# First layer's graph steps woven into the source count and the rank, three per four scan units after that

### What is the reference?

```python
h = relu(layer_norm(x))
proj = (h @ gat_w.T).reshape(n, 4, 64)
e = leaky_relu(s_src[src] + s_tgt[tgt], 0.2)              # an edge's four scores
agg = segment_sum(proj[src] * softmax_over_target(e), tgt)  # the graph steps
deg = segment_sum(ones, src)                              # the count of sources
perm = argsort(deg + deg_noise, stable=True)              # the rank
y = mamba(h[perm])      # in-projection, conv, dt, B, C; h = dA*h + dBx; y = h @ C
...                     # gate, feed-forward, norms
x = x + layer_0;  x = x + layer_1   # layer_1: a second graph attention
```

### What does the change do?

The class of the graph steps, its tiles and its semaphores move ahead of the count. Four steps then run in the fill of the count, 60 in its loop (each with two blocks of the count), 3 while the keys are stored, and 49 in the rank, one per block. The scan keeps 336 steps: of each four units the second (n % 4 == 1) has none. The scan's inner loop over the states is written out. The rank compares each block on VectorE with itself and the blocks behind it alone, and TensorE adds up the columns of that comparison for the later blocks; the scatter moves into the same stage. `wrow` has two buffers instead of four. Since the graph's accumulators and turned matrices keep three PSUM banks throughout, the projections run on five banks instead of eight: x and z share one pair, the two halves of the transpose one bank, and several SBUF tiles are shared.

```diff
+HISTS = ET // HB
+LOOP_C = (HISTS - 4) // 8
+KEYED = 4 + 4 * LOOP_C
+RANKED = KEYED + 3
+MAIN = RANKED + NT
+UNITS = 2 * S
+PER = (STEPS - MAIN) // NTT
+turn_of = lambda n: n * 3 % 4 < 3
...
+        wrow = sb("wrow", [P, 2, KT, ROW], F32, scan_ctx)
...
+        psAcc = ps("psAcc", [P, 2, 512], F32, scan_ctx)
+        psS = ps("psS", [P, 1024], BF16, scan_ctx)
...
+            def act_step(self, act, j, u):
+                self.weights(act, j, u % 2)
+                self.stage_idx(act, j + 4, u % 4)
+                self.prepare(act, j, u)
+
+
+            def pe_step(self, pe, j, u):
+                self.sum_edges(pe, j - 1, (u + 3) % 4, 0, 2)
+                self.turn(pe, j + 2, (u + 2) % 4)
+                self.sum_edges(pe, j - 1, (u + 3) % 4, 2)
+                self.target_scores(pe, j + 2, u % 2)
+
+
+            def dve_step(self, dve, j, u, quad, first=None, second=None, third=None):
+                tile = self.tile_of(dve, j - 2)
+                self.scores_start(dve, j + 1, (u + 1) % 2, (u + 1) % 4, quad)
+                if first:
+                    first()
+                self.scores_add(dve, j + 1, (u + 1) % 2)
+                self.evacuate(dve, j - 2, u % 2, tile)
+                self.scores_leaky(dve, j + 1, (u + 1) % 2)
+                if second:
+                    second()
+                self.scores_max(dve, j + 1, (u + 1) % 2)
+                if third:
+                    third()
+                self.weigh(dve, j, u % 4)
...
+                        def hot_low(b, u):
+                            dve.wait_ge(hist_done, ONE + b)
+                            dve.tensor_tensor(oh_lo[:, u, :, :], iota_t[:, :, :],
+                                              lo[:, dyn(b * HB, HB)].unsqueeze(1).to_broadcast([P, P, HB]), ALU.is_equal)
+
+                        def hot_high(b, u):
+                            dve.tensor_tensor(oh_hi[:, u, :, :], iota_t[:, 0:NT, :],
+                                              hi[:, dyn(b * HB, HB)].unsqueeze(1).to_broadcast([P, NT, HB]), ALU.is_equal
+                                              ).then_inc(oh_ready, 1)
...
-                        with dve.Fori(0, ET // HB // 2) as i:
-                            for u in range(2):
-                                b = 2 * i + u
-
-                                dve.wait_ge(hist_done, ONE + 2 * i + u)
-                                dve.tensor_tensor(oh_lo[:, u, :, :], iota_t[:, :, :],
-                                                  lo[:, dyn(b * HB, HB)].unsqueeze(1).to_broadcast([P, P, HB]), ALU.is_equal)
-                                dve.tensor_tensor(oh_hi[:, u, :, :], iota_t[:, 0:NT, :],
-                                                  hi[:, dyn(b * HB, HB)].unsqueeze(1).to_broadcast([P, NT, HB]), ALU.is_equal
-                                                  ).then_inc(oh_ready, 1)
...
+                        with dve.Fori(1, LOOP_C + 1) as q:
+                            for u in range(4):
+                                b = q * 8 - 4 + 2 * u
+                                gat.dve_step(dve, q * 4 + u, u, q + (u + 1) // 4, lambda: hot_low(b, 0), lambda: hot_high(b, 0),
+                                             lambda: both(b + 1, 1))
...
+                        def count(b, u):
+                            pe.wait_ge(oh_ready, ONE + b + 1)
+                            for t in range(HB):
+                                ins = pe.matmul(psH[:, 0:NT], oh_lo[:, u, :, t], oh_hi[:, u, :, t],
+                                                start=False, stop=False, skip_group_check=True)
+                            ins.then_inc(hist_done, 1)
...
+                        with pe.Fori(1, LOOP_C + 1) as q:
+                            for u in range(4):
+                                gat.pe_step(pe, q * 4 + u, u)
+                                for k in range(2):
+                                    count(q * 8 - 4 + 2 * u + k, k)
...
+                        for a in range(NT):
+                            gat.gather(pool, RANKED + 4 + a, (RANKED + a) % 4)
+                            if a % G == 0 and a >= G:
+                                scatter(a // G - 1)
+                        scatter(NG - 1)
...
-                                dve.tensor_scalar(less[:, :], keys[:, dyn(i * P, NP)], key[:, dyn(i, 1)], 0.0, ALU.is_lt,
-                                                  ALU.add, accum_out=rk[:, 0, dyn(i, 1)]).then_inc(ranked, 1)
...
-                    def _(act):
-                        act.wait_ge(keys_loaded, ONE + 16)
-                        with act.Fori(NT - ACT_TILES, NT) as i:
-                            act.activation(sign[:, :], keys[:, dyn(i * P, NP)], ACT.Sign, bias=key[:, dyn(i, 1)], scale=-1.0
...
+                        def compare(a):
+                            dve.wait_ge(col_done, ONE + a)
+                            dve.tensor_scalar(less[:, a % 2, a * P:NP], keys[:, a * P:NP], key[:, a:a + 1], 0.0, ALU.is_lt,
+                                              ALU.add, accum_out=rk[:, 0, a:a + 1]).then_inc(less_ready, 1)
+
+                        def ties(a):
+                            link(dve.scalar_tensor_tensor(tie[:, :], keys[:, a * P:(a + 1) * P], key[:, a:a + 1], tri[:, :],
+                                                          ALU.is_equal, ALU.mult, accum_out=rk[:, 1, a:a + 1]))
...
+                        def ranks(g):
+                            at = slice(g * G, (g + 1) * G)
+                            dve.wait_ge(less_ready, ONE + (g + 1) * G)
+                            link(dve.tensor_tensor(rk[:, 0, at], rk[:, 0, at], rk[:, 1, at], ALU.add))
+                            link(dve.scalar_tensor_tensor(rk[:, 0, at], iota[:, at], float(P), rk[:, 0, at], ALU.mult, ALU.add))
+
+                            dve.wait_ge(col_done, ONE + (g + 1) * G)
+                            dve.tensor_tensor(rank[:, at], rk[:, 0, at], psR[:, at], ALU.subtract).then_inc(rank_out, 1)
...
+                        for a in range(NT):
+                            j = RANKED + a
+                            gat.dve_step(dve, j, j % 4, (j + 1) // 4, lambda: compare(a), lambda: ties(a))
+                            if a % G == G - 1:
+                                ranks(a // G)
...
+                        for a in range(NT):
+                            j = RANKED + a
+                            gat.pe_step(pe, j, j % 4)
+
+                            pe.wait_ge(less_ready, ONE + a + 1)
+                            pe.wait_ge(rank_out, ONE + (a + 1) // G)
+                            for b in range(a + 1, NT):
+                                ins = pe.matmul(psR[:, b:b + 1], less[:, a % 2, b * P:(b + 1) * P], ones_b[:, :],
+                                                start=False, stop=False, skip_group_check=True)
+                            if a < NT - 1:
+                                ins.then_inc(col_done, 1)
...
-            psT = ps("psT", [P, 2, 512], F32, c)
-            psX = ps("psX", [P, 4, 512], F32, c)
+
+            wa, dtv = dtx, xd
+            psT = ps("psT", [P, 512], F32, c)
+            psX = ps("psX", [P, 2, 512], F32, c)
...
+                    def split_x(t):
+                        act.wait_ge(m["x_done"], ONE + t + 1)
+                        act.wait_ge(m["carry"], ONE + t)
+                        act.copy(xp[:, :, 3:3 + T], psX[:, 0:2, 0:T]).then_inc(m["xp_ready"], 1)
+
+                    def split_z(t):
+                        act.wait_ge(m["z_done"], ONE + t + 1)
+                        if t >= 1:
+                            act.wait_ge(m["sz_ready"], ONE + t)
+                            act.wait_ge(m["st_sz"], ONE + 16 * t)
+                        act.copy(zh[:, :, :], psX[:, 0:2, 0:T]).then_inc(m["zh_ready"], 1)
+                        act.activation(sz[:, :, :], psX[:, 0:2, 0:T], ACT.Tanh).then_inc(m["thz_ready"], 1)
...
-                    def split_xz(t):
-                        act.wait_ge(m["xz_done"], ONE + t + 1)
-                        act.copy(xp[:, t % 2, :, 3:3 + T], psX[:, 0:2, 0:T]).then_inc(m["xp_ready"], 1)
-                        act.copy(zh[:, t % 2, :, :], psX[:, 2:4, 0:T]).then_inc(m["zh_ready"], 1)
-                        act.activation(thz[:, t % 2, :, :], psX[:, 2:4, 0:T], ACT.Tanh).then_inc(m["thz_ready"], 1)
...
-                            split_xz(t + 1)
+                            split_x(t + 1)
+                            split_z(t + 1)
+                        if t >= 1:
+                            act.wait_ge(m["st_dt"], ONE + 16 * t)
...
-                        if t + 1 < NTT:
-                            conv(t + 1, 1)
                         dve.wait_ge(m["exp_ready"], ONE + t + 1)
+                        if t >= 1:
+                            dve.wait_ge(m["st_dtx"], ONE + 16 * t)
...
+                    def project(t, part):
+                        pe.wait_ge(m["xsT_copied"], ONE + 2 * t + 2)
+                        if part == 1:
```

(189 more changed lines are left out.)

800 lines of the change are left out of this document (401 added, 399 removed).

### What did one profiled run look like?

How to read it: one execution, slowest core, us unless ns; L and a number is a source line. 1 busy time by engine, 2 the same in 40 slices (tenths; PEclk the granted TensorE clock), 3 DMA queues, 4 the chain that set the end, 5 groups by cost and what they waited for, 6 DMA issues and landing times. The chain is left out here.

```text
span 6229.3 us, 114645 instructions
## 1 busy us (share of the span) xinstructions
PE 4229.5 (68%) x20568; PEld 2679.0 (43%) x20569; DVE 3830.1 (61%) x9319; ACT 2644.3 (42%) x6554; POOL 3433.2 (55%) x3545
## 2 busy tenths in 40 slices
PE   4650375788788888888887476646776667767674
PEld 3540132454444444444544365524444444444442
DVE  4879465788888888888886477743333333333334
ACT  3029445777777777777774355510000000000000
POOL 0001102777777777777774111037777777777774
PEclk8555677999999999999998788867667776777766
DMA  4011233444444444444434211133333333333334
GB/s 129 19 51 34 77 104 127 116 110 121 121 121 120 121 120 120 121 121 121 120 108 122 86 48 44 39 91 106 107 106 106 106 106 106 106 106 106 106 106 144
DMA packets 292938, 630.67 MB, mean 101 GB/s; under 512 B 65889, under 2 KB 176750, under 8 KB 292751
## 3 DMA queue, kind: packets, MB, share of 16 engines
q0 software_dynamic: 170032, 475.60, 28.0%
q1 hardware_dynamic: 122847, 154.43, 7.6%
HBM read 552.39 MB, written 77.40 MB: 101 GB/s over the span
## 5 line engine op out<-in xcount | busy, mean ns | idle before, releaser
L1038 POOL DMA_INDIRECT ring<-row_d,idx_stage x1812 | 1760.8, 972 | 896.6 <-issue 495.7
L2018 POOL DMA_INDIRECT ring<-row_d,idx_stage x1612 | 1528.7, 948 | 651.5 <-issue 490.1
L2103 PE MATMUL psAcc<-ring,sel 128*128 x3424 | 1417.0, 560 | 637.9 <-SPq L2049 515.5
L2103 PEld LDWEIGHTS psAcc<-ring,sel 128*128 128x128 f32 x3424 | 839.7, 269 | 1214.9 <-issue 1086.8
L2083 DVE TENSOR_TENSOR acc<-acc,psAcc 128x260 f32 x856 | 364.2, 426 | 1288.5 <-PE psAcc L2103 1262.2
L1148 PE MATMUL psAcc<-wrow,sel 128*128 128x260 f32 x3616 | 1006.8, 401 | 0.5 <-DVE wrow L1135 0.5
L2030 ACT COPY idx_stage<-src_tbl 128x2 uint32 (+1 forms) x806 | 154.2, 192 | 1882.3 <-SPq L2054 1851.4
L1148 PEld LDWEIGHTS psAcc<-wrow,sel 128*128 128x128 f32 x3616 | 631.9, 192 | 235.9 <-DVE wrow L1135 144.6
L1135 DVE TENSOR_TENSOR wrow<-ring,psW 128x780 f32<-128x780 f32 (+2 forms) x900 | 622.6, 692 | 1.0 <-ACT psW L1128 1.0
L1356 PE MATMUL psY<-hc,ident 128*128 128x448 f32 x896 | 463.1, 599 | 224.0 <-DVE hc L1301 223.5
L1048 ACT ACTIVATE square<-iota_b,dst_tbl 128x128 bf16<-128x128 bf16 x1820 | 580.9, 392 | 0.0
(11 more groups left out here) (333 smaller groups left out, 5945.0 us busy)
## 6 DMA issues: line engine op xcount, KB each, us to landing
ring<-row_d,idx_stage POOLq DMA_INDIRECT x3424
xg<-in_x SPq DMA_DIRECT2D x14, 896.0 KB, 7.4
row_d<-rg SPq DMA_DIRECT2D x7, 924.0 KB, 5.0
row_d<-acc SPq DMA_DIRECT2D x7, 910.0 KB
h_d<-hg SPq DMA_DIRECT2D x7, 896.0 KB, 8.9
keys<-key_d SPq DMA_DIRECT2D x1, 6272.0 KB, 18.3
xs<-hs_d SPq DMA_DIRECT2D x14, 448.0 KB, 5.1
sz_d<-sz SPq DMA_DIRECT2D x14, 448.0 KB
```

Source lines behind the costliest of these rows:

```text
L1038: pool.indirect_dma_start(ring[:, u, t, :], None, row0_d, bass.IndirectOffsetOnAxis(idx_stage[:, u, t:t + 1], 0)).then_inc(gathered[u], 16)
L2018: pool.indirect_dma_start(ring1[:, u, t, :], None, row1_d, bass.IndirectOffsetOnAxis(idx1[:, u, t:t + 1], 0)).then_inc(gathered1[u], 16)
L2103: ins = pe.matmul(psAcc[:, p, 0:ROW], sel1[:, p, t, :], ring1[:, dyn(chunk % SLOTS1, 1), t, :].rearrange("p a r -> p (a r)"), start=(t == ...
```

### How fast was the old version?

| | us |
|---|---|
| median of three runs (6223.46 to 6227.82) | 6223.68 |
| the profiled execution: its own time | 6231.14 |
| its span, first to last instruction | 6229.3 |
| PE busy (matmul) | 4229.5 (68%) |
| DVE busy | 3830.1 (61%) |
| ACT busy | 2644.3 (42%) |
| POOL busy | 3433.2 (55%) |

### Did it help?

Change in run time: +1.7%.

The change made the kernel slower. Beside the kernel before on the same chip it takes 6332.2 us (6328.5 to 6335.1) against 6225.8, a ratio of 1.017 (95% interval 1.0152 to 1.0187). The forecast of 6155 us had the wrong sign, and the time lies outside its range.

What follows compares the result with a forecast made beforehand. GpSimd's gathers were taken to bound the scan before, VectorE after. Scan savings of 385 and 18 us against +200 count, +75 rank and scatter and +60 projections gave -68 us: 6155 us, range 6050 to 6265.

Steps and rivals of the forecast that it cites:

- GpSimd sets the pace of the scan before, and stands idle ahead of it.: Scan and stages ahead: gathers make a unit with its step take 5.11 us; GpSimd does nearly nothing in some 840 us before.
- Four scan units, one of them bare at 4 us, take 17 us, and the scan saves 385 with 18 more from its fill.: Scan: four units take about 17 us against 20.4, 112 groups save 385 us, the fill ahead saves 18 more.
- the price of the bare unit: Scan: a unit without a graph step was put at 4 us, with nothing covering the way to the next B.
- The strongest way to the other side: Scan: bare unit hides nothing, four units take 18.3 us, scan saves 240, kernel about 6300 us; slower overall had chance 0.23.
- The count grows by 200 us, at 5.8 us per step.: Count: 198 us of VectorE becomes 60 steps of 5.8 us plus fill and keys, some 400; +200 us.
- Rank and scatter grow by 75.: Rank with scatter: about 295 us becomes about 370, from 49 steps with half comparisons, GpSimd's floor and the scatters; +75 us.
- The projections lose 60 on five banks.: Projections, some 340 us: longer waits for shared banks and stores, 4 us per tile; +60 us.

### Why was the prediction wrong?

The forecast was -68 us, the outcome +102 in the profiled span. The main cause is TensorE's clock in the scan. Each four scan units hold a bare one, without a graph step, and in it TensorE is idle for 2.5 us. In the kernel before, where every unit had a step, the granted clock was 0.99 in the scan; after, it was 0.88, a mix of the two levels of 1.2 and 2.4 GHz. Right behind the gap two sums take up to 1.86 us instead of 1.02 (1.50 in the mean) and the broadcast of B and C mostly 0.95 instead of 0.54. VectorE cannot begin the next unit before them. So the unit relieved of its step takes 5.03 us in the mean, as long as a unit with its step before (5.02 inside a tile of 448 nodes). With spare matmuls that did nothing but keep TensorE busy in this gap, the clock was 0.99 and the kernel took 6180.6 us, 0.991 (0.990 to 0.993) of the kernel before. So the lower clock costs 152 us, more than the whole loss, and without it the change would have been a gain. The Trainium skill, "TensorE: Matmul & The Clock Gate", What's actually happening, says that the throttled state is the default and activity releases it; this case's traces agree, with 0.88 against 0.99 and 1.86 us against 1.02.

Point by point:

- **GpSimd sets the pace of the scan before, and stands idle ahead of it.** Right. After, it is busy for 251 of 400 us in the scan instead of 304.
- **Four scan units, one of them bare at 4 us, take 17 us, and the scan saves 385 with 18 more from its fill.** This step failed, at the price of the bare unit. Inside a tile four units took 18.19 us in the mean, and the stage saved 207. The price of 4 us was worked out from matmul times of a trace in which TensorE always had graph work; those times held only at the clock that this work kept up. With TensorE kept busy, a bare unit took 4.22 us in the mean, the unit two behind it 4.61 instead of 5.14, and four 16.87, so the 17 holds at the full clock. Of the 152 us, the bare units make 91 (112 times 0.81), the units two behind them 52 (98 times 0.53), and the units that cross from one tile to the next 8. The stage then took 1975 us, against the 1931 that the forecast came to. The 44 us left lie at these crossings: the 20.4 us of before were a mean with them in it, the 17 had none, and 13 crossings took 9.55 us each with TensorE kept busy (8.25 before). At 4.94 above the 4.61 of such a unit inside a tile that is 64 us; 16.87 in place of 17 gives 15 back, and a fill that saved 21 in place of 18 gives 3. Why a crossing became longer was not tried.
- **The strongest way to the other side: a bare unit that hides nothing, 18.3 us for four, about 6300 us, slower.** This is near what came, but through another mechanism. The hand-over alone, at the full clock, leaves the change faster than before. Moving the bare unit to a place where the next broadcast is not waiting behind it gained 54 us, left the clock at 0.88, and left the kernel slower than before (6278.2 us).
- **The count grows by 200 us, at 5.8 us per step.** It grew by 239, at 6.26 us. The forecast added up VectorE's work and left out that VectorE's comparisons hold GpSimd's gathers. In the count two of a step's four gathers start while a comparison of VectorE runs and end 0.82 us after it, 1.5 and 1.7 us long instead of 0.95, and VectorE then waits 1.4 us per step for the rows. With the comparisons cut to a few columns the gathers took 946 ns and the kernel 54 us less.
- **Rank and scatter grow by 75.** Near: 68. GpSimd sets the pace there, as the forecast had it: its 227.4 us of work and 112.3 us of issue fill the 340 us from 660 to 1000.
- **The projections lose 60 on five banks.** Overpriced: 5. The 4 us per tile came from no row of the trace before; they were a guess.

So the miss of 170 us is the clock's 152, the crossings' 44 and the count's 39, less 55 from the projections, 7 from the rank and 3 from behind the scan.

Behind all of this stands one comparison. With all steps taken out of the scan its stage is 343 us shorter, 1.02 us for each of 336 steps, since most of a step fits into waits that the scan has anyway (and since the clock falls to 0.51 without them). The 116 steps that were moved cost 2.65 us each in the count and the rank, net of what the rank's rewritten comparison saves. The forecast had each of them save 3.5 us in the scan (403 over 116). They saved 1.8 (207 over 116), and 3.1 with TensorE kept busy.

### What carries over to other kernels?

Before work is taken out of a loop, ask what else it was doing there: it may be what keeps TensorE's clock up, and without it the matmuls left on the critical path slow down, as the sums and the broadcast did here. Price a moved piece at the place it leaves as well as where it goes, with the second limit of the loop and not with the first alone. Where the clock falls and TensorE has a short gap, a run with spare matmuls in the gap shows whether the gap is the cause.

### What did the runs show of the hardware?

- With TensorE idle for 2.5 us in each group of four units (18.2 us in the mean), the granted clock was 0.88 over 400 us; with 21 small matmuls in that gap (2.46 us) it was 0.99. With all graph work out of the scan it was 0.51.
- Early in the kernel it went the other way: in the count, where TensorE now has graph work too, the granted clock is 0.82 over 260 to 580 us, with TensorE busy for 304.7 of 320; before, it was 0.50 over 260 to 400 us, with 126.5 of 140. No run took this rise apart.
- An indirect gather of GpSimd took 0.95 us alone and ended 0.82 us after a VectorE comparison of two SBUF tiles that it had started under. The mean was 946, 1271 and 1553 ns with comparisons of 218, 1089 and 1879 ns. One that started under a VectorE product with an input in PSUM took 0.95. In the scan too, a gather that started under VectorE's scan with its inputs in SBUF took 1.81 us (2057.10 us, kernel after). The Trainium skill, "SBUF — State Buffer", Who interferes with whom, says that a VectorE instruction with two SBUF inputs contends with a GpSimd instruction that reads SBUF; the gathers here, whose indices lie in SBUF, agree. That the reading of the indices is what is held no run here shows. The same section of the Trainium skill infers that the descriptor generation of a DMA issued by GpSimd needs the write interface, which such an instruction leaves free. By that alone a gather would not be held; here it was, and the measurement decides.
